# A sixth sender column fetched row by row in a graph attention kernel, and another order of the first transfers

**Profile.** One profiled execution on the slowest core, in us unless ns is written; L12 is line 12 of the kernel. 1 busy time (PEld: TensorE's weight loads), 2 busy tenths in 40 slices (PEclk: granted clock), 3 DMA queues, 4 the chain that ended last, 5 costly groups with the idle time before them and its releaser, 6 DMA issues. The chain is left out here.

```text
span 5454.0 us, 64454 instructions
## 1 busy us (share of the span) xinstructions
PE 1116.8 (20%) x8383; PEld 508.4 (9%) x8383; DVE 4320.8 (79%) x4065; ACT 2888.0 (53%) x3445; POOL 3587.4 (66%) x3683
## 2 busy tenths in 40 slices
PE   8999999913000000000000000000000000000000
PEld 3444444412000000000000000000000000000000
DVE  7999988753698888888888888888888888888882
ACT  7999999811354444444444454454454454454440
POOL 2444420077777777777777777777777777777757
PEclk9999999955555555555555555555555555555555
DMA  8888888722232332332332332332332333333322
GB/s 227 264 262 263 263 260 268 237 46 59 64 101 77 89 89 77 89 89 77 89 89 76 89 89 77 89 89 77 89 86 79 89 86 79 89 81 84 87 58 50
DMA packets 326140, 630.21 MB, mean 116 GB/s; under 512 B 126683, under 2 KB 130292, under 8 KB 325550
## 3 DMA queue, kind: packets, MB, share of 16 engines
q1 hardware_dynamic: 200862, 501.41, 28.3%
q0 software_dynamic: 117904, 125.12, 12.1%
q10 hardware_dynamic: 7040, 0.89, 0.1%
HBM read 391.97 MB, written 235.04 MB: 115 GB/s over the span
## 5 line engine op out<-in xcount | busy, mean ns | idle before, releaser
L1044 POOL DMA_INDIRECT se<-s_proj,idx x2053 | 1938.8, 944 | 626.2 <-issue 625.6
L1044 POOL DMA_INDIRECT r_se<-s_proj,idx x1026 | 968.9, 944 | 313.0 <-issue 313.0
L1134 ACT ACTIVATE held_ps<-exin 128x96 f32<-128x96 f32 x135 | 34.2, 254 | 1915.3 <-DVE z L1206 1909.4
L1354 PE MATMUL a_ps<-r_ident,r_state 128*4 128x128 f32 x1 | 0.4, 374 | 3996.5 <-DVE drop L1383 3996.5
L490 DVE TENSOR_TENSOR_SCAN sums<-keepb,sums,msg 128x1024 f32<-128x1024 bf16 x201 | 472.6, 2351 | 31.3 <-DVE msg L481 27.3
L1245 DVE TENSOR_TENSOR_SCAN work_ps<-work_ps,wse 128x1632 f32<-128x1632 f32 x135 | 479.0, 3549 | 4.7
L419 ACT ACTIVATE hidden<-h_ps,r_b1g 128x1024 f32<-128x1024 f32 x404 | 459.8, 1138 | 4.0 <-PE h_ps L363 4.0
L1192 DVE TENSOR_TENSOR_SCAN held_ps<-held_ps,rnew 128x1536 f32<-128x1536 f32 x135 | 452.2, 3350 | 4.6
L1206 DVE TENSOR_TENSOR z<-se,held_ps 128x1536 f32<-128x1536 f32 (+1 forms) x90 | 244.9, 2721 | 249.6 <-DMA se<-s_proj,idx 236.2
L374 PE MATMUL v_ps<-hidden,r_w2g 64*64 64x512 f32 x1616 | 438.3, 609 | 17.1 <-issue 2.4
L375 PE MATMUL g_ps<-hidden,r_w2g 64*64 64x512 f32 x1616 | 438.3, 616 | 0.0
(11 more groups left out here) (210 smaller groups left out, 4649.0 us busy)
## 6 DMA issues: line engine op xcount, KB each, us to landing
states<-arows SPq DMA_DIRECT2D x133, 864.0 KB
edges<-in_edge_attr SPq DMA_DIRECT2D x202, 512.0 KB, 4.8
sums<-rows SPq DMA_DIRECT2D x402, 256.0 KB
rs<-sums SPq DMA_DIRECT2D x133, 768.0 KB, 5.2
fetched<-s_proj SPq DMA_DIRECT2D x6304, 0.2 KB
keepb<-keep SPq DMA_DIRECT2D x404, 128.0 KB, 3.8
fetched<-s_proj ACTq DMA_DIRECT2D x3040, 0.2 KB
se<-s_proj,idx POOLq DMA_INDIRECT x2053
```

Source lines behind the costliest of these rows:

```text
L1044: pool.indirect_dma_start(out=se[b][:, k, :], out_offset=None, in_=D["s_proj"], in_offset=bass.IndirectOffsetOnAxis(ap=node[:, k:k + 1], a ...
```

**Starting point.**

- time, median of 3 runs: 5455.48 us (5454.78 to 5457.94)
- the profiled execution: 5455.84 us, span 5454.0 us
- busy: TensorE (PE): 1116.8 us, 20%
- busy: VectorE (DVE): 4320.8 us, 79%
- busy: ScalarE (ACT): 2888.0 us, 53%
- busy: GpSimd (POOL): 3587.4 us, 66%

**Computes.**

```python
# layer 0: messages from the edge features, summed by receiver
m = silu(silu(ea @ W1 + b1) @ W2 + b2) * sigmoid(silu(ea @ G1 + g1) @ G2 + g2)
x = x + h + segment_sum(m, dst)
# layer 1: h = relu(layernorm(x)), 4 heads of 16
s_proj, r_proj = h @ Ws + bs, h @ Wr + br
se, re = s_proj[src], r_proj[dst]
logits = einsum(mish(se + re), aw) + ab
alpha = softmax of logits over the edges of one receiver
x = x + segment_sum(alpha * se, dst)
```

**Modification.** It does four things. The pattern of columns that are fetched row by row has six entries in nine chunks instead of five. The split of each column is fixed: SyncE issues 80 rows and ScalarE 48, where SyncE had 80 or 96. ScalarE takes its rows in pieces of 16 instead of 8 and issues all pieces of a chunk ahead of the exponent; before, two pieces of 8 stood there and the rest before the last copy of the chunk. At the start, six weight transfers move from ScalarE's queue to SyncE's, behind the first edge block, and SyncE waits for all weights before it issues the receiver indices and further edge blocks.

```diff
-HALF = GANG // 2
-PATTERN = [(0, 0), (0, 2), (1, 0), (1, 2), (2, 1)]
+PATTERN = [(0, 0), (0, 2), (1, 0), (1, 2), (2, 0), (2, 2)]
-SHARE = [5, 5, 6, 5, 6]
+SHARE = 5
-SP_ROWS = [(ahead, j, g) for ahead, j in COMING for g in range(SHARE[j])]
-ACT_ROWS = [(ahead, j, h) for ahead, j in COMING for h in range(SHARE[j] * 2, P // HALF)]
+SP_ROWS = [(ahead, j, g) for ahead, j in COMING for g in range(SHARE)]
+ACT_ROWS = [(ahead, j, g) for ahead, j in COMING for g in range(SHARE, P // GANG)]
...
             load(0, 0)
+            sp.dma_start(R["w2g2"][0:F, :], A["L0_gnn_W2"]).then_inc(weights_in, 16)
+            sp.dma_start(R["w2g2"][F:2 * F, :], A["L0_gnn_G2"]).then_inc(weights_in, 16)
+            for k in range(2):
+                rows_k = slice(F * k, F * k + F)
+                sp.dma_start(b2[rows_k, :], column(A["L0_gnn_b2"]), **one).then_inc(weights_in, 16)
+                sp.dma_start(g2[rows_k, :], column(A["L0_gnn_g2"]), **one).then_inc(weights_in, 16)
+            sp.wait_ge(first_in, 16 * FIRST_WEIGHTS)
+            sp.wait_ge(weights_in, 16 * WEIGHTS)
             sp.wait_ge(padded, 2)
...
-            act.dma_start(R["w2g2"][0:F, :], A["L0_gnn_W2"]).then_inc(weights_in, 16)
-            act.dma_start(R["w2g2"][F:2 * F, :], A["L0_gnn_G2"]).then_inc(weights_in, 16)
-            for k in range(2):
-                rows_k = slice(F * k, F * k + F)
-                act.dma_start(b2[rows_k, :], column(A["L0_gnn_b2"]), **slow).then_inc(weights_in, 16)
-                act.dma_start(g2[rows_k, :], column(A["L0_gnn_g2"]), **slow).then_inc(weights_in, 16)
...
-                for ahead, j, h in pieces:
+                for ahead, j, g in pieces:
                     m = (s + ahead) * NPICK + j
-                    if h == SHARE[j] * 2 and not (isinstance(m, int) and m < NPICK):
+                    if g == SHARE and not (isinstance(m, int) and m < NPICK):
                         act.wait_ge(placed, m + 1)
                         act.sem_inc(act_turn, 1)
-                    g, q0 = h // 2, h % 2 * HALF
-                    nodes = registers(f"own{'' if isinstance(s, int) else 's'}{ahead}_{j}_{h}")
-                    act.reg_load(nodes, R["picks"][g:g + 1, bass.ds(m, 1), q0:q0 + HALF].rearrange("a i q -> a (i q)"))
-                    for q in range(HALF):
+                    rows_at = registers(f"own{'' if isinstance(s, int) else 's'}{ahead}_{j}_{g}")
+                    act.reg_load(rows_at, R["picks"][g:g + 1, bass.ds(m, 1), :].rearrange("a i q -> a (i q)"))
+                    for q in range(GANG):
...
-                    fetch(ahead_s, lots[b][0:2])
+                    fetch(ahead_s, lots[b])
                     act.wait_ge(exin_ready, c + 1)
...
-                    fetch(ahead_s, lots[b][2:])
                     act.wait_ge(summed, c + 1)
```

More of the change, by code:

```diff
@@ L64 @@
 COMING = [divmod(LEAD + k, NPICK) for k in range(NPICK)]
-SP_ROWS = [(ahead, j, g) for ahead, j in COMING for g in range(SHARE[j])]
-ACT_ROWS = [(ahead, j, h) for ahead, j in COMING for h in range(SHARE[j] * 2, P // HALF)]
-SP_FIRST = [(0, j, g) for j in range(LEAD) for g in range(SHARE[j])]
-ACT_FIRST = [(0, j, h) for j in range(LEAD) for h in range(SHARE[j] * 2, P // HALF)]
+SP_ROWS = [(ahead, j, g) for ahead, j in COMING for g in range(SHARE)]
+ACT_ROWS = [(ahead, j, g) for ahead, j in COMING for g in range(SHARE, P // GANG)]
+SP_FIRST = [(0, j, g) for j in range(LEAD) for g in range(SHARE)]
+ACT_FIRST = [(0, j, g) for j in range(LEAD) for g in range(SHARE, P // GANG)]
 BIG = 1e30
@@ L1097, in registers @@
             def registers(name):
-                return [act.alloc_register(f"{name}_{q}") for q in range(HALF)]
+                return [act.alloc_register(f"{name}_{q}") for q in range(GANG)]
             def fetch(s, pieces):
-                for ahead, j, h in pieces:
+                for ahead, j, g in pieces:
                     m = (s + ahead) * NPICK + j
-                    if h == SHARE[j] * 2 and not (isinstance(m, int) and m < NPICK):
+                    if g == SHARE and not (isinstance(m, int) and m < NPICK):
                         act.wait_ge(placed, m + 1)
                         act.sem_inc(act_turn, 1)
-                    g, q0 = h // 2, h % 2 * HALF
-                    nodes = registers(f"own{'' if isinstance(s, int) else 's'}{ahead}_{j}_{h}")
-                    act.reg_load(nodes, R["picks"][g:g + 1, bass.ds(m, 1), q0:q0 + HALF].rearrange("a i q -> a (i q)"))
-                    for q in range(HALF):
-                        at = act.snap(nodes[q], donate=True, min_val=0, max_val=(NN - 1) * 4 * F)
-                        act.dma_start(fetched[j][h * HALF + q:h * HALF + q + 1, :].bitcast(u8), s_bytes[:, bass.ds(at, 4 * F)]).then_inc(fetched_in[j], 16)
+                    rows_at = registers(f"own{'' if isinstance(s, int) else 's'}{ahead}_{j}_{g}")
+                    act.reg_load(rows_at, R["picks"][g:g + 1, bass.ds(m, 1), :].rearrange("a i q -> a (i q)"))
+                    for q in range(GANG):
+                        at = act.snap(rows_at[q], donate=True, min_val=0, max_val=(NN - 1) * 4 * F)
+                        act.dma_start(fetched[j][g * GANG + q:g * GANG + q + 1, :].bitcast(u8), s_bytes[:, bass.ds(at, 4 * F)]).then_inc(fetched_in[j], 16)
             def body(at, last=False):
```

**Forecast.** The prediction took GpSimd's issue of gathers to bound the attention loop and so the kernel's end. Its sum was 5455.5 - 17.5 (gathers) - 3 (start) = 5435 us, range 5426 to 5452 us.

**Effect.** Run time stayed within half a per cent, down by 0.21%.

The changed kernel takes 5444.18 us (5442.01 to 5447.5) against 5456.35 us (5453.63 to 5457.94) for the kernel before, in runs side by side: a ratio of 0.9979, 95% interval 0.9972 to 0.9985, so about 12 us or 0.2% faster. The profiled execution went from a span of 5454.0 us to 5444.0 us.

The account below looks back on a forecast made before the run.

Parts of the forecast that it names:

- within 0.2%: Whole kernel: the outcome that its time stays within 0.2% of the kernel before, chance 0.08, beside 0.87 faster and 0.05 slower.
- GpSimd paces the attention stage, so 14 gathers of 1.25 us give 17.5 us: Attention loop: one more column of every 216 leaves GpSimd, 14 gathers over 14 rounds, saving 17.5 us.
- ScalarE's 32 rows fit ahead of the exponent: Attention chunk: 32 row issues at 0.43 us take 13.8 us, fitting the 15.01 us idle before the exponent by about 1 us.
- the strongest case against: Attention loop: at 0.5 us a row 32 issues take 16.0 us; half the 1 us excess stays in 126 chunks, about 5498 us.
- The start gives 3 us: Kernel start: weights in by some 8 us, dst transfer (source of the masks) some 7 us later; estimated saving 3 us.

**Why the prediction was right in the main and wrong in one term.**

The forecast was 5435 us in a range of 5426 to 5452 us, faster with a chance of 0.87; the kernel took 5444.18 us, 12 us less than before where 20 were forecast. The main cause of the gain is the 14 gathers taken from GpSimd, and the missing part is a term with the wrong sign: the new start, forecast to give 3 us, costs about 4. The time still fell in the range because that term is small beside the gathers; the forecast gave no reason for its upper bound. The ratio of 0.9979 lies at the edge of "within 0.2%", which had a chance of 0.08.

**GpSimd paces the attention stage, so 14 gathers of 1.25 us give 17.5 us: right.** The changed kernel and the kernel before with only the new start, still five columns, took 5443.73 and 5460.63 us on one chip: 16.9 us apart. In the traces of the attention loop GpSimd has no wait over 0.3 us before or after the change, and the gathers of the stage take 17.2 us less in those two runs. In the changed kernel's own first profile it was 15.4 us, since there each gather took some 0.7 ns longer (3922.9 us over 3137 gathers, against 3938.3 us over 3151). These rows sum GpSimd's own time, not that of the transfers. The Trainium skill states why ("Perfetto Trace Analysis", DMA Instruction — SWDGE (GPSIMD)): the profile's end of such an instruction is when the descriptors are made, not when the data has moved. The trace agrees: a chunk's last gather ended on GpSimd at 3013.03 us (it started at 3012.09 us and took 0.94 us), and VectorE got its data at 3017.06 us.

**ScalarE's 32 rows fit ahead of the exponent: right, and the strongest case against did not come.** ScalarE issues 32 rows in a line there, 16 before; the case against was 0.5 us a row, a late exponent and some 5498 us. The rows went out at 0.42 to 0.45 us each (29 in 12.06 us, 28 in 12.55 us) and ended 3.0 us ahead of the exponent in one chunk and 0.5 us ahead in the next. That the rows were moved ahead is worth nothing that these runs can tell apart: with one of the two pieces of 16 rows put back behind the exponent, before the chunk's last copy, the ratio to the kernel before was 0.9975, against 0.9979 and 0.9977 for the change, with intervals of some 0.0007 to 0.0009 to either side. VectorE then waited 385 us for ScalarE instead of 359 us for gathers, and the end stayed where GpSimd set it. Whether a later change could use the slack that the move leaves was not tried.

**The start gives 3 us: wrong in sign.** The two facts behind it were right: the weights were in at 7.89 us, and the receiver indices left at 8.03 us instead of 1.19 us. The step that failed is the term itself: it credited 3 us to the earlier weights and put no price on the later indices, as if TensorE's first matmul set the stage's pace. It doesn't. SyncE issues edge blocks 0 to 3 ahead of the masks, but the first scan needs the masks, and SyncE issues edge block 4 only after they have been made from the indices, stored and loaded again. TensorE's first matmul on block 4 came at 41.56 us in the kernel before and at 47.38 us in the changed kernel, after a wait of 3.4 and 5.2 us for the block. (TensorE's matmuls on block 1 took longer in the changed kernel, 1.06 us for one of its second layer instead of about 0.6 us, but as TensorE then waited for block 4 all the same, that set nothing.) In all eight profiles GpSimd's next stage began 1048.6 to 1050.8 us after this matmul, while the matmul itself came anywhere from 39.99 to 47.38 us: it carries the delay of the start to the end of the stage. What has to be in before the stage runs at its own pace is thus 1.6 MB of indices, with three edge blocks of 0.5 MB sent beside them, and the hold lets the DMA engines run nearly empty before any of that leaves. Each row of the next two fences is a stretch in us, its length, busy time of TensorE, its weight loads, VectorE, ScalarE and GpSimd (with instructions), TensorE's granted clock (no reading here rests on it), the DMA engines' busy share, and GB/s. The kernel before:

```profile
4.00:13.00 9.00, 0.00 (x0) 0.00 (x0) 0.00 (x0) 0.00 (x0) 4.86 (x10) 1.00 0.99 211
```

The changed kernel:

```profile
4.00:13.00 9.00, 4.05 (x20) 1.21 (x24) 0.58 (x4) 3.01 (x3) 4.86 (x10) 1.00 0.70 24
```

In these 9 us the kernel before moved 211 GB/s, 1.9 MB; the changed kernel moved 24 GB/s, 0.2 MB, while its TensorE already worked 4 us. (The same window had 91 GB/s in a second profile of the changed kernel, and 34 GB/s with the new start and five columns.) It had won the first matmuls and then stood still: TensorE waited 10.7 us for edge block 1, VectorE 14.7 us for the indices, and the first scan came at 35.54 instead of 30.05 us. With five columns and the new start alone the kernel was 3.6 us slower than before (5460.63 against 5456.99 us); with six columns and the old start it was 18.5 us faster (5442.23 against 5460.71 us on another chip). In all five profiles with the weights first and the hold, the stage behind the edge network begins at 1094.57 to 1096.62 us; in the two with the old start at 1088.56 and 1091.11 us.

Two other readings of the start were tried. The first is that TensorE's wait for edge block 1 costs the time: with block 1 issued ahead of the indices the wait fell from 10.7 to 1.9 us, and the kernel took 5447.66 us, at 0.9977 of the kernel before no better than the change; its first matmul on block 4 came at 45.16 us, where the other profiles with this start have 44.50 to 47.38 us. The other reading is that the hold alone costs it: without the hold, the six weight transfers still on SyncE ahead of the indices, these left at 5.00 us, block 4 was issued at 31.20 us as in the kernel before (31.12 us), and the kernel took 5444.36 us, 16.4 us below the kernel before, against 18.5 us with the whole old start. So most of the cost seems to be the hold's.

The Trainium skill bears on the weights' early arrival ("DMA: Bandwidth & Descriptors", Issuing engines are not separate DMA queues): transfers from all engines end on the same 16 DMA engines and interleave there, so another queue saves only the issuing engine's time. The trace agrees: the first weights are issued from ScalarE's queue in both kernels, and they landed 12.5 to 12.8 us after their issue beside SyncE's large transfers, 3.6 to 3.7 us with those held.

What stays open: whether the six transfers on SyncE cost anything beside the hold. The 2.1 us between the run without the hold and the run with the old start is within the spread of their executions (5442.63 to 5446.16 and 5438.77 to 5444.45 us), and the two profiles with the old start differ by 2.6 us in the mark.

**What to carry to other kernels.**

Where one engine's instructions follow each other with nothing but their own issue between them, work taken off that engine is worth its pitch times its count (here 16.9 us measured for 17.5), while a reorder on an engine with slack may be worth nothing, as ScalarE's rows were here: test the two apart. At a kernel's start ask what has to be loaded before the pipeline runs at its own pace, in bytes, and keep the DMA engines full of it. Here a start that held the large transfers back for the small ones cost about 4 us although the first matmul came 9 us earlier. And compare a start over several executions: one mark differed by 3 us between two profiles of one kernel.

**What the runs showed of the hardware.**

The busy share of the DMA engines says little about bytes when transfers are small: 0.70 busy at 24 GB/s from 4 to 13 us in the changed kernel, where the kernel before had 0.99 at 211 GB/s. The pitch of GpSimd's gathers isn't the same in every execution: 1.2499 us in the kernel before, 1.2500 and 1.2505 us in two profiles of the changed kernel, 1.2511 us without the hold. Over 3137 gathers that spread is 3.8 us, as large as the cost of the start; no run here shows what it comes from.
